# One-hots of first members through TensorE and ScalarE in a graph layer with neighbour maxima

**Profiler page.** One profiled execution on the slowest core, in us unless ns is written; L12 is line 12 of the kernel. 1 busy time (PEld: TensorE's weight loads), 2 busy tenths in 40 slices (PEclk: granted clock), 3 DMA queues, 4 the chain that ended last, 5 costly groups with the idle time before them and its releaser, 6 DMA issues.

```text
span 2512.0 us, 48558 instructions
## 1 busy us (share of the span) xinstructions
PE 2132.3 (85%) x12832; PEld 1617.1 (64%) x12832; DVE 2245.8 (89%) x4815; ACT 1933.8 (77%) x3314; POOL 1885.0 (75%) x1861
## 2 busy tenths in 40 slices
PE   4888788878887898889888989869898999888886
PEld 2666566656665666667666666646666777666664
DVE  3999799989988999999998999979999999999895
ACT  7887678668775888888887888858888888888752
POOL 4777777777767777777776777777777777777775
PEclk8999899999998999999999999989999999999998
DMA  5444444453445434443344433454334443344421
GB/s 177 136 141 121 109 132 148 139 110 121 127 138 129 124 117 126 150 146 120 121 134 139 138 119 118 141 128 140 117 119 139 148 125 116 113 141 128 123 59 47
DMA packets 202570, 317.93 MB, mean 127 GB/s; under 512 B 59966, under 2 KB 85962, under 8 KB 202178
## 3 DMA queue, kind: packets, MB, share of 16 engines
q1 hardware_dynamic: 115826, 197.71, 23.9%
q0 software_dynamic: 82176, 114.59, 18.5%
q10 hardware_dynamic: 4176, 1.52, 0.2%
HBM read 405.28 MB, written 16.78 MB: 168 GB/s over the span
## 4 chain that ended last, share of the span: by engine, by line
DVE 56%; issue 15%; PE 10%; DMA 8%; POOL 5%; DVEq 3%; ACT 2%; POOLq 1%; ACTq 0%; SPq 0%
DVE nearest L850 19%; DVE hot L836 8%; DMA got<-in_x,index 7%; PE near_ps L732 6%; DVE got L973 4%; POOL got L454 4%; DVE got L963 4%; DVE got L976 3%; DVE key_left L883 2%; DVE got L978 2%; DVE word_top L885 2%; DVE word_top L881 2%; PE out_ps L752 1%; DMA got_more<-in_x,index_more 1%; DVE first_far L894 1%
## 5 line engine op out<-in xcount | busy, mean ns | idle before, releaser
L454 POOL DMA_INDIRECT got<-in_x,index x1664 | 1825.9, 1097 | 589.8 <-issue 466.7
L732 PE MATMUL near_ps<-heads,hot 128*128 128x256 f32 x5920 | 1442.3, 390 | 315.4 <-DVE nearest L850 313.2
L732 PEld LDWEIGHTS near_ps<-heads,hot 128*128 128x128 f32 x5920 | 1114.2, 193 | 576.9 <-DVE nearest L850 378.5
L850 DVE TENSOR_TENSOR nearest<-near_ps,nearest 128x1024 f32<-128x1024 f32 (+2 forms) x632 | 748.8, 1185 | 80.2 <-issue 35.0
L577 ACT ACTIVATE got<-ones_col 128x3328 f32<-128x3328 f32 x128 | 381.0, 2977 | 0.0
L541 ACT ACTIVATE val<-z_ps,rank_col 128x1024 f16<-128x1024 f32 (+1 forms) x256 | 228.0, 890 | 163.4 <-PE z_ps L699 163.4
L836 DVE TENSOR_SCALAR hot<-val 127x128 f32<-127x128 f16 (+7 forms) x896 | 281.3, 388 | 0.0
L560 ACT ACTIVATE far<-val,beyond 128x128 bf16<-128x128 f16 (+7 forms) x488 | 253.6, 589 | 0.1
L546 ACT ACTIVATE mask_t<-adj_sb 128x2048 bf16<-128x2048 int32 x128 | 243.5, 1902 | 11.5 <-DMA adj_sb<-in_adj_turned 11.5
L550 ACT ACTIVATE mask_t<-mask_t 128x2048 bf16<-128x2048 bf16 x128 | 242.5, 1894 | 0.0
L572 ACT ACTIVATE nearest<-near_ps 128x1024 f32<-128x1024 f32 x128 | 130.9, 1022 | 109.9 <-PE near_ps L732 109.8
(11 more groups left out here) (126 smaller groups left out, 2175.0 us busy)
## 6 DMA issues: line engine op xcount, KB each, us to landing
adj_sb<-in_adj_turned SPq DMA_DIRECT2D x512, 256.0 KB
xx_sb<-in_x_both SPq DMA_DIRECT2D x128, 256.0 KB
got<-in_x,index POOLq DMA_INDIRECT x1664
out<-y SPq DMA_DIRECT2D x128, 128.0 KB
heads<-in_x_near SPq DMA_DIRECT2D x32, 384.0 KB, 3.8
hot<-vacant ACTq DMA_DIRECT2D x80, 12.0 KB
got_more<-in_x,index_more POOLq DMA_INDIRECT x48
w_sb<-in_L_gnn_W SPq DMA_DIRECT2D x1, 512.0 KB, 9.8
```

What stands on the lines that cost most here:

```text
L454: pool.indirect_dma_start(out=to, out_offset=None, in_=x_rows, in_offset=bass.IndirectOffsetOnAxis(ap=at, axis=0), bounds_check=a.g * (N + ...
L732: mm = pe.matmul(near_ps[:, buffer_of(a, k), s - k * ROUND:s - k * ROUND + 1, :], hot[:, a.i, s * P:(s + 1) * P], heads[:, a.side, c, None ...
L850: dve.tensor_tensor(nearest[:, a.i, 0:n, :], near_ps[:, buffer_of(a, k), 0:n, :], nearest[:, a.i, 0:n, :], ALU.max).then_inc(near_taken, 1)
```

**Old kernel.**

| what | value |
|---|---|
| time, median of 3 | 2511.3 us (2510.33 to 2511.38) |
| profiled execution, span | 2512.0 us |
| TensorE matmul busy | 2132.3 us (85%) |
| VectorE busy | 2245.8 us (89%) |
| ScalarE busy | 1933.8 us (77%) |
| GpSimd busy | 1885.0 us (75%) |
| chain that ended last | VectorE 56%, issue 15%, TensorE 10%, DMA 8%, GpSimd 5% |

**Task.**

```python
mask = A != 0                                   # 8 graphs, 2048 x 2048, int32 of 0 and 1
scores = jnp.where(mask, -jnp.arange(N), -inf)
vals, idx = jax.lax.top_k(scores, 25)           # the 25 lowest-numbered neighbours
feats = where(valid, X[idx], -inf)              # rows of 256 floats
agg = feats.max(axis=2)
agg = jnp.where(degree <= 25, jnp.maximum(agg, 0.0), agg)
out = relu(concat([X, agg]) @ W + b)
x = layernorm(x + out)
```

**Modification.** The one-hots of the first member of each chunk (rank 0) come from a matmul of the mask with `first_b` (own mark less all lower marks in the chunk) into the shared `z_ps`, and a Relu of ScalarE into `hot`; VectorE makes those of rank 1 on. The near rounds, the first among them, are taken into the gathered rows in `got` by maxima in place, three runs of four rows in turn, so that each round waits for the one three before it; the separate tile `nearest`, its copy by ScalarE and one of the two early maxima are gone, and the first round waits for the gathered rows. The mask is made by one Sign of the unsigned view, without the Square behind it. The index of the gathered rows is computed by ScalarE.

```diff
+            pool.memset(first_b[:], -1.0).then_inc(const_pool, 1)
...
# ScalarE
-            def take_sign(a):
+            def make_mask(a):
                 act.wait_ge(adj_in[a.i], (16 * PIECES) * a.before + 16 * PIECES)
-                act.activation(mask_t[:, a.q, :], adj_sb[:, a.i, :], ACT.Sign).then_inc(sign_ready, 1)
-
-            def make_mask(a):
-                act.wait_ge(sign_ready, done(a.T))
-                act.activation(mask_t[:, a.q, :], mask_t[:, a.q, :], ACT.Square).then_inc(mask_ready, 1)
+                act.activation(mask_t[:, a.q, :], adj_sb[:, a.i, :].bitcast(U32), ACT.Sign).then_inc(mask_ready, 1)
...
-            def copy_first_round(a):
-                act.wait_ge(near_ready, rounds_done(a.g, a.t, 0))
-                act.wait_ge(agg_ready, done(a.T - 2))
-                act.activation(nearest[:, a.i, :, :], near_ps[:, buffer_of(a, 0), :, :],
-                               ACT.Copy).then_inc(near_copied, 1)
...
+            def mark_first(a, half):
+                chunks = len(PLAN[a.t])
+                first, last = ((0, min(FIRST, chunks)), (FIRST, chunks))[half]
+                if first >= last:
+                    return
+                act.wait_ge(firsts_in_ps, 2 * a.T + (half + 1 + BASE))
+                act.activation(hot[0:P - 1, a.i, first * P:last * P],
+                               z_ps[0:P - 1, half * BANK:half * BANK + (last - first) * P],
+                               ACT.Relu).then_inc(first_made, 2 if half == 0 and chunks <= FIRST else 1)
+
+            def find_rows(a):
+                act.wait_ge(over_ready, done(a.T))
+                act.sem_inc(index_begun, 1)
+                act.activation(index[:, a.q, :], top[:, a.q, 0:FAR], ACT.Identity,
+                               bias=row_base[:, bass.ds(a.g, 1)], scale=-1.0 / 256).then_inc(index_ready, 1)
...
# ScalarE, step
                 if a4.there:
                     make_low(a4)
                     make_vacant(a4)
+                if a2.there:
+                    mark_first(a2, 0)
                 if last.there:
                     deviate(last)
                 if a5.there:
                     move_ranks(a5, 0)
                 if a5.there:
                     move_ranks(a5, 1)
+                if a2.there:
+                    mark_first(a2, 1)
...
# TensorE
+            def firsts(a, before, beside, half):
+                chunks = len(PLAN[a.t])
+                first, last = ((0, min(FIRST, chunks)), (FIRST, chunks))[half]
+                if first >= last:
+                    return
+                if half == 0 and before.there:
+                    pe.wait_ge(val_ready, 2 * before.T + (2 + BASE))
+                elif half == 1 and beside.there:
+                    pe.wait_ge(val_ready, 2 * beside.T + (1 + BASE))
+                pe.wait_ge(first_made, 2 * a.T + (half + BASE))
+                for c in range(first, last, BANK // P):
+                    n = min(BANK // P, last - c) * P
+                    to = half * BANK + (c - first) * P
+                    mm = pe.matmul(z_ps[:, to:to + n], first_b[:], mask_t[:, a.q, c * P:c * P + n], start=True,
+                                   stop=True, skip_group_check=True)
+                mm.then_inc(firsts_in_ps, 2 if half == 0 and chunks <= FIRST else 1)
+
-            def rank(a, half):
+            def rank(a, before, half):
                 first, last = ((0, FIRST), (FIRST, CH))[half]
                 pe.wait_ge(val_ready, 2 * a.T + (half + BASE))
+                if half == 0 and before.there:
+                    pe.wait_ge(first_made, 2 * before.T + (1 + BASE))
...
# TensorE, near
+                if k == len(PLAN[a.t]) // ROUND:
+                    pe.wait_ge(hot_ready, done(a.T))
                 if k == 0:
-                    pe.wait_ge(hot_ready, done(a.T))
+                    pe.wait_ge(first_made, 2 * a.T + (2 + BASE))
...
-                if k == BUFFERS:
-                    pe.wait_ge(near_copied, done(a.T))
-                else:
-                    pe.wait_ge(near_taken, taken(a.g, a.t, k - BUFFERS if k > BUFFERS else k + 1 - BUFFERS))
+                pe.wait_ge(near_taken, rounds_done(a.g, a.t, k - BUFFERS))
...
# TensorE, step
+                if a2.there:
+                    firsts(a2, a4, a5, 0)
                 if a2.there or a5.there:
...
                     mm.then_inc(small_in_ps, 1)
                 if a5.there:
-                    rank(a5, 0)
+                    rank(a5, a2, 0)
                 if a1.there:
                     near(a1, 2)
                     near(a1, 3)
                 if a5.there:
-                    rank(a5, 1)
+                    rank(a5, a2, 1)
+                if a2.there:
+                    firsts(a2, a4, a5, 1)
...
# VectorE
-                s = 0
-                for r in range(p[0]):
+                s = len(p)
+                for r in range(1, p[0]):
...
                 dve.wait_ge(near_ready, rounds_done(a.g, a.t, k))
-                if k == 1:
-                    dve.wait_ge(near_copied, done(a.T))
-                else:
-                    dve.wait_ge(near_taken, taken(a.g, a.t, k - 1))
-                dve.tensor_tensor(nearest[:, a.i, 0:n, :], near_ps[:, buffer_of(a, k), 0:n, :],
-                                  nearest[:, a.i, 0:n, :], ALU.max).then_inc(near_taken, 1)
+                if k == 0:
+                    dve.wait_ge(rows_in, done(a.T))
+                if k >= RUNS:
+                    dve.wait_ge(near_taken, rounds_done(a.g, a.t, k - RUNS))
+                dve.tensor_tensor(got[:, a.q, at:at + n, :], near_ps[:, buffer_of(a, k), 0:n, :],
+                                  got[:, a.q, at:at + n, :], ALU.max).then_inc(near_taken, 1)
...
-                dve.wait_ge(over_ready, done(a.T))
-                row_of(index[:, a.q, :], top[:, a.q, 0:FAR], a).then_inc(index_ready, 1)
...
             def combine_early(a):
-                dve.wait_ge(near_taken, taken(a.g, a.t, ROUNDS[a.t] - 1))
-                dve.wait_ge(rows_in, done(a.T))
-                m = mark(dve.tensor_tensor(got[:, a.q, 0:ROUND, :], got[:, a.q, 0:ROUND, :],
-                                           got[:, a.q, ROUND:EARLY, :], ALU.max))
-                after(m)
+                dve.wait_ge(near_taken, rounds_done(a.g, a.t, ROUNDS[a.t] - 1))
                 mark(dve.tensor_tensor(got[:, a.q, 0:ROUND, :], got[:, a.q, 0:ROUND, :],
-                                       nearest[:, a.i, :, :], ALU.max))
+                                       got[:, a.q, ROUND:EARLY, :], ALU.max))
...
# VectorE, step
                     if a1.there:
+                        take_near(a1, 0)
                         take_near(a1, 1)
```

More of the change, by code:

```diff
@@ L33 @@
 ROUND = 4
+RUNS = 3
 BUFFERS = 2
@@ L54 @@
 I32 = mybir.dt.int32
+U32 = mybir.dt.uint32
 def build(nc, x, x_near, x_both, adj_turned, w, bias, out):
@@ L72, in build @@
     NR = max(ROUNDS)
-    TAKEN_SUM = ROUND_SUM - PG
     CH = max(len(p) for p in PLAN)
@@ L81, in build @@
     assert all(list(p) == sorted(p, reverse=True) for p in PLAN)
-    assert EARLY + ROUND + 1 == FAR and EARLY == 2 * ROUND and EARLY >= UNDER_WAY
+    assert RUNS * ROUND + 1 == FAR and EARLY + ROUND + 1 == FAR and EARLY == 2 * ROUND and EARLY >= UNDER_WAY
     assert N % PIECES == 0 and CH % HEAD_PIECES == 0 and PACE[-1] < FAR
@@ L101, in build @@
         local_b = sb("local_b", [P, P], BF16)
+        first_b = sb("first_b", [P, P], BF16)
         later_b = sb("later_b", [P, 2 * (CHUNKS + 1 + CHUNKS)], BF16)
@@ L143, in build @@
         got = sb("got", [P, 4, FAR, C], F32)
-        nearest = sb("nearest", [P, 2, ROUND, C], F32)
         got_more = sb("got_more", [P, MORE, C], F32)
@@ L200, in build @@
         heads_in = [sem(f"heads_in{i}") for i in range(2)]
-        sign_ready = sem("sign_ready")
         mask_ready = sem("mask_ready")
@@ L212, in build @@
         ranks_in_ps = sem("ranks_in_ps")
+        firsts_in_ps = sem("firsts_in_ps")
+        first_made = sem("first_made")
         val_ready = sem("val_ready")
@@ L220, in build @@
         over_ready = sem("over_ready")
+        index_begun = sem("index_begun")
         index_ready = sem("index_ready")
@@ L235, in build @@
         near_ready = sem("near_ready")
-        near_copied = sem("near_copied")
         near_taken = sem("near_taken")
@@ L250, in build @@
         vec = sem("vec")
-        CONST_FILLS = 20 + WORD
-        CONST_POOL = CONST_FILLS + 6 + WORD
+        CONST_FILLS = 21 + WORD
+        CONST_POOL = CONST_FILLS + 7 + WORD
         def done(T):
@@ L261, in rounds_done @@
             return g * ROUND_SUM + (ROUND_AT[t] + k + 1 + BASE)
-        def taken(g, t, k):
-            return g * TAKEN_SUM + (ROUND_AT[t] - t + k + BASE)
         def buffer_of(a, k):
@@ L324, in step @@
                 now = Tile(pair, u, 2)
-                ahead = Tile(pair, u, LEAD + 2)
-                if ahead.there:
-                    sp.wait_ge(sign_ready, done(ahead.T - 2))
```

(37 more changed lines are left out.)

**Effect.** The edit cost 14.8% of the run time.

The changed kernel takes 2883.14 us (median of 4 runs, 2878.63 to 2888.02) beside 2510.82 us for the kernel before: 1.148 times as long, 95% interval 1.1466 to 1.1494. The direction was forecast, the size was not: 372 us more instead of 144 us, outside the range of 2570 to 2710 us.

What follows compares the result with a forecast made beforehand. VectorE looked like the limit, with TensorE close behind and able to take over. From 2511 us, less 313 of waits, plus 110 to 130 of matmuls and 320 to 345 of new wait: 2630 to 2675; predicted 2655, range 2570 to 2710.

Steps and rivals of the forecast that it cites:

- The direction: Whole kernel: slower, given a chance of 0.84; faster by over 0.2% had 0.13, within 0.2% had 0.03.
- TensorE could become the limit: Whole kernel: TensorE, 85% busy close behind VectorE's 89%, may become the limit, and then neither engine's saving helps.
- a lighter VectorE: VectorE: rank 0 one-hots and one combining maximum go, the first near round comes; net roughly 150 us less.
- The new wait: TensorE before the first rank matmul: stands still about 2.7 us per step for ScalarE's Relu, 320 to 345 us.
- The added matmuls: TensorE: three more 512-column matmuls per tile, 0.85 to 1.0 us per step, 110 to 130 us in the sum.
- the price of the wait: TensorE behind the small reads: about 2.7 us over 128 steps, entered in the sum as 320 to 345 us.
- The sum: Whole kernel: 2511 less 313, plus 110 to 130, plus 320 to 345, gives 2630 to 2675 us.
- the slack: TensorE's near matmuls: 313.2 us of waits for VectorE to free a PSUM buffer, about 2.45 us per step.
- some would stay: TensorE's near matmuls: some waits for VectorE will stay after 313 us is taken off; no size given.

**Why the prediction had the direction right and the size wrong.**

The forecast was 2655 us (2570 to 2710); the kernel took 2883.14 us against 2510.82 us before. The main cause: TensorE's rank matmuls (those that count the ranks into the shared PSUM tile) must wait until ScalarE has read the first members' matmuls out of that tile, ScalarE does that only behind its small reads of other results, and so TensorE stands idle about 2.67 us in nearly every step and its near matmuls (one-hots times feature rows) are slow behind it in 113 of the 119 steps that can be compared. In a step read closely TensorE works at half its clock for about 3 us there. With that one Relu moved ahead of the small reads, and every instruction kept, the kernel took 2500.47 us: 383 us of wait and its consequences went.

- That TensorE could become the limit, and that a lighter VectorE would then not help, was right. VectorE became 134 us lighter, with about 150 us forecast, but TensorE's share of the chain that ended last rose from 10% to 54%, and VectorE's waits for near rounds from 7.8 to 455.3 us.
- The new wait was sized rightly: about 2.7 us per step and 320 to 345 us in all were forecast from the kernel before, 2.67 us and 333.9 us are in the trace after.
- The added matmuls were sized rightly, as far as the trace tells: 110 to 130 us were forecast from the rank matmuls; 240 of the 360 have records, busy for 90.1 us, and with an estimated 26 us for the rest they come to about 116 us. They are not enough for the loss, nor needed for one: with all of them kept and only the wait gone, the kernel is back at 2500.47 us, and a wait of 3.20 us put into the kernel before, without them, made it 2998.21 us. What they cost in the changed kernel beside the wait was not measured by itself.
- The step that failed is the price of the wait. The sum counted it by its length alone, as if TensorE went on afterwards at the same pace; the half clock behind it had no term. In that step the granted clock falls from 1.00 to 0.50, and sixteen near matmuls take 4.76 us in place of 3.62 us. With the same wait filled by eleven useless matmuls per step the clock stayed up and the kernel took 2674.11 us (one run), so the half clock and what followed from it cost about 209 us. The trace of the kernel before held a sign of it: behind idle stretches of 2.40 and 1.63 us the same sixteen took 5.48 us at half clock.
- A second, smaller miss lies in the slack. The 313.2 us of TensorE's waits for VectorE were taken off whole, with only a remark that some would stay; 93.0 us stayed. The wait put alone into the kernel before shows how: there 223.0 us stayed, since VectorE itself was held up by the near rounds behind the wait.

The forecast plus the 209 us is 2864 us, within 1% of what was measured, but that closeness is partly luck: the 93.0 us that stayed are not in it.

TensorE's own account shows both misses. By the sum its idle time should have grown by 7 to 32 us and its busy time by 110 to 130 us. Its idle time grew by 112 us (before rank matmuls 329.6 us more, before near matmuls 220.0 us less, the rest about even). Its busy time grew by 253 us, of which the near matmuls' growth is 150.5 us and the rank matmuls' 32.9 us, both without more work, and the added matmuls with a record are 90.1 us, less what overlaps.

The rest of the change is not the cause: with the one-hots of first members back on VectorE, and the near rounds taken into the gathered rows, the single Sign, ScalarE's index and SyncE's loads of the adjacency (one tile less ahead, which the diff leaves out) kept, the kernel took 2530.68 us, 0.7% over the 2512.6 us that the kernel before took beside it. That the lighter VectorE brings so little once the wait is gone (0.4% below the kernel before) goes with the first near round's new wait for the gathered rows, 184.0 us of VectorE's time in that run, and with a chain in which GpSimd and the DMA have 39%. No run took that wait out, so its share is read from the trace and not shown by an experiment.

**What to carry to other kernels.**

When work moves into a tile that two uses share, look at who must empty it and what stands ahead of that reader in its own engine's queue: here the position of one Relu decided over 383 us. A wait of TensorE has two prices, its length and the slower work behind it, so look at the granted clock behind every recurring idle stretch. Slack that is read as a sum over the run cannot be set whole against a new wait at another place of the loop between two engines: of 313.2 us, 93.0 us stayed in the changed kernel and 223.0 us with a wait put in alone.

**What was not expected of the hardware.**

An idle time of about 2.66 us per step, with TensorE busy on both sides of it, was enough to put the granted clock to 0.50 in most steps, and in the step shown it stayed below 1.00 for about 3 us of uninterrupted work. It need not fall during the idle time: in one step it was 1.00 through a wait of 2.67 us and fell only behind it, and in six of 119 steps the matmuls behind the wait were not slow at all (3.62 us). A wait of 3.20 us put into the kernel before went further in the same way: the clock was 0.50 for the 4.85 us behind it (1416.65 to 1421.50 in the step shown), and sixteen near matmuls took 5.97 us. A gap of 0.91 us in a step of the kernel before left it at 1.00. Work whose results nobody reads kept the clock up and more than paid for itself: 2674.11 us against 2883.14 us.
